# A graph network and mixture-of-experts kernel: expert weights split once, routing factor on activations, output normalised on GpSimd

### Which function is being tuned?

```python
# x (8, 1024, 128), adj (8, 1024, 1024); float32
def gnn(x, adj, mask, weight, ...):             # 5 layers
    A = (adj != 0); h = x
    for l in range(5):
        m = einsum('bnd,de->bne', h, weight[l])
        h = gru_cell(einsum('bij,bid->bjd', A, m), h, ...)
    return h * mask[..., None]

def ffn(x, Wr, br, W1, b1, W2, b2, gamma, beta):  # 8 experts, 2 used by each batch
    rw = softmax(mean(x, axis=1) @ Wr + br)       # then capacity scaling, a second softmax
    top_w, top_i = top_k(rw, 2); top_w = softmax(top_w)
    y = gelu(x @ W1[e] + b1[e]) @ W2[e] + b2[e]   # 128 -> 256 -> 128
    out = sum over the two experts of top_w * y
    return layer_norm(out + x) * gamma + beta

x = x + gnn(layernorm(x), ...)
x = x + ffn(layernorm(x), ...)
```

### What was edited?

The weights of all eight experts are loaded, split into high and low parts and stored to DRAM during the graph layers (two experts for each pair of batches); the expert stage loads the split weights. The second expert's routing factor (relative to the first) goes onto the rounded activations, and the first's onto the copy of the mixture. VectorE no longer normalises the output: GpSimd does, as a multiply and an add with a precomputed shift, and its normalisations in the graph layers and in between take the same form. Beta is added to x1 before it is stored. The order of the loads in the expert stage changes.

```diff
@@ -111,18 +112,28 @@
             pool.wait_ge(step_sem, step)
             nc.gpsimd.tensor_tensor(rstd[:, 0:blocks], rstd[:, 0:blocks], neg_half[:, 0:blocks], ALU.pow).then_inc(done_sem, 1)
 
-        def norm_apply(pool, blocks, src, dst, mv, rstd, stats_sem, stats_count, step_sem, step, done_sem):
-
+        def scale_and_shift(pool, mv, rstd, shift, stats_sem, stats_count, step_sem, step):
+
+            blocks = mv.shape[1]
             pool.wait_ge(stats_sem, stats_count)
             detach(pool)
             nc.gpsimd.tensor_scalar(rstd[:, 0:blocks], mv[:, :, 1], LN_EPS, None, ALU.add).then_inc(step_sem, 1)
-            pool.wait_ge(step_sem, step)
-            nc.gpsimd.tensor_tensor(rstd[:, 0:blocks], rstd[:, 0:blocks], neg_half[:, 0:blocks], ALU.pow).then_inc(step_sem, 1)
+            nc.gpsimd.tensor_scalar(shift[:, 0:blocks], mv[:, :, 0], -1.0, None, ALU.mult).then_inc(step_sem, 1)
             pool.wait_ge(step_sem, step + 1)
             detach(pool)
+            nc.gpsimd.tensor_tensor(rstd[:, 0:blocks], rstd[:, 0:blocks], neg_half[:, 0:blocks], ALU.pow).then_inc(step_sem, 1)
+            pool.wait_ge(step_sem, step + 2)
+            detach(pool)
+            nc.gpsimd.tensor_tensor(shift[:, 0:blocks], shift[:, 0:blocks], rstd[:, 0:blocks], ALU.mult).then_inc(step_sem, 1)
+
+        def norm_apply(pool, blocks, src, dst, mv, rstd, shift, stats_sem, stats_count, step_sem, step, done_sem):
+
+            scale_and_shift(pool, mv, rstd, shift, stats_sem, stats_count, step_sem, step)
+            pool.wait_ge(step_sem, step + 3)
+            detach(pool)
             for k in range(blocks):
-                ins = nc.gpsimd.tensor_scalar(dst[:, k, :], src[:, k, :], mv[:, k, 0:1], rstd[:, k:k + 1],
-                                              ALU.subtract, ALU.mult)
+                ins = nc.gpsimd.tensor_scalar(dst[:, k, :], src[:, k, :], rstd[:, k:k + 1], shift[:, k:k + 1],
+                                              ALU.mult, ALU.add)
             ins.then_inc(done_sem, 1)
...
@@ -387,13 +398,17 @@
 
                         b = 2 * p + lane
                         pool.wait_ge(x1_done, 2 * b + 2)
-                        detach(pool)
-                        pool.dma_start(batch(x1_dram, b), xbuf[lane][:]).then_inc(x1z_stored, 16)
-                        norm_apply(pool, KB, xbuf[lane], z_nat, mv2[lane], rstd, stats_done, number + 1,
-                                   norm_step, 2 * number + 1, ln2_done)
+                        norm_apply(pool, KB, xbuf[lane], z_nat, mv2[lane], rstd, shift, stats_done, number + 1,
+                                   norm_step, 4 * number - 1, ln2_done)
                         pool.wait_ge(ln2_done, b + 1)
                         detach(pool)
                         pool.dma_start(batch(z_dram, b), z_nat[:]).then_inc(x1z_stored, 16)
+                        for h in range(2):
+                            x_half = xbuf[lane][:, hblocks(h), :]
+                            nc.gpsimd.tensor_tensor(x_half, x_half, beta_rep[:], ALU.add).then_inc(xb_step, 1)
+                        pool.wait_ge(xb_step, 2 * b + 2)
+                        detach(pool)
+                        pool.dma_start(batch(x1_dram, b), xbuf[lane][:]).then_inc(x1z_stored, 16)
                         nc.gpsimd.tensor_tensor(z_fold[:], z_nat[:, 0:HK, :], z_nat[:, HK:KB, :], ALU.add).then_inc(fold_step, 1)
                         pool.wait_ge(fold_step, 3 * b + 1)
...
 
+                    def load_expert(p, j):
+
+                        e = 2 * p + j
+                        pool.dma_start(e_raw[j][:, 0, :], W1[e]).then_inc(e_loaded[j], 16)
+                        pool.dma_start(e_raw[j][:, 1, :].rearrange("p (c d) -> p c d", d=D),
+                                       W2.rearrange("e (c p) d -> e p c d", p=P)[e]).then_inc(e_loaded[j], 16)
+
+                    def split_expert(p, j):
+
+                        e = 2 * p + j
+                        pool.wait_ge(e_hi_done, e + 1)
+                        nc.gpsimd.tensor_tensor(e_split[j][:, :, 1, :], e_raw[j][:], exact(e_split[j][:, :, 0, :]),
+                                                ALU.subtract).then_inc(e_lo_done, 1)
+                        pool.wait_ge(e_lo_done, e + 1)
+                        detach(pool)
+                        pool.dma_start(ws_dram[e], exact(e_split[j][:])).then_inc(ws_stored, 16)
+
+                    for j in range(2):
+                        load_expert(0, j)
+                    pool.wait_ge(params_loaded, 96)
                     with pool.Fori(0, PAIRS - 1) as p:
                         for lane in range(2):
                             number = 4 * p + 2 + lane
-                            norm_apply(pool, KB, xn[lane], xn[lane], mv1[lane], rstd, stats_done, number + 1,
-                                       norm_step, 2 * number + 1, ln1_done[lane])
+                            norm_apply(pool, KB, xn[lane], xn[lane], mv1[lane], rstd, shift, stats_done, number + 1,
+                                       norm_step, 4 * number - 1, ln1_done[lane])
                             pool.wait_ge(ln1_done[lane], p + 2)
+                        for j in range(2):
+                            split_expert(p, j)
+                        pool.wait_ge(ws_stored, 32 * p + 32)
+                        for j in range(2):
+                            load_expert(p + 1, j)
                         for lane in range(2):
                             norm_out(p, lane, 4 * p + 4 + lane)
-                    pool.wait_ge(params_loaded, 96)
+                    for j in range(2):
+                        split_expert(PAIRS - 1, j)
+                    pool.wait_ge(ws_stored, 16 * E)
 
...
                             act.wait_ge(h_done, s + 1)
                             nc.scalar.activation(hT_hi[lane][:, half(h)], hT[lane][:, half(h)], ACT.Copy).then_inc(hT_hi_done[lane], 2)
 
+                    def round_expert(p, j):
+
+                        act.wait_ge(e_loaded[j], 32 * p + 32)
+                        detach(act)
+                        nc.scalar.activation(e_split[j][:, :, 0, :], e_raw[j][:], ACT.Copy).then_inc(e_hi_done, 1)
+
                     def pair(p, last):
                         slot(p, 0, 2)
...
                     i, parity = bt
                     for k in range(TOP_K):
                         e = sp.value_load(expert_row[0:1, bass.ds(k * B + number(bt), 1)], min_val=0, max_val=E - 1)
-                        sp.dma_start(w_raw[parity][:, k, 0:F], W1[e]).then_inc(w1_loaded[parity][k], 16)
-                        sp.dma_start(w_raw[parity][:, k, F:2 * F].rearrange("p (c d) -> p c d", d=D),
-                                     W2.rearrange("e (c p) d -> e p c d", p=P)[e]).then_inc(w2_loaded[parity], 16)
+                        sp.dma_start(exact(w_sp[parity][:, k, 0]), ws_dram[e][:, 0]).then_inc(w1_loaded[parity][k], 16)
+                        sp.dma_start(exact(w_sp[parity][:, k, 1]), ws_dram[e][:, 1]).then_inc(w2_loaded[parity][k], 16)
 
                 def refill(bt):
 
                     i, parity = bt
-                    sp.wait_ge(w1_split, 2 * number(bt) + 2)
+                    sp.wait_ge(zt_done, 2 * number(bt) + 2)
                     detach(sp)
-                    sp.wait_ge(w2_split, 2 * number(bt) + 2)
+                    sp.dma_start(z_in[parity][:], batch(z_dram, number(bt) + 2)).then_inc(z_in_loaded[parity], 16)
+                    sp.wait_ge(y_mm, 2 * number(bt) + 2)
+                    detach(sp)
                     gather((i + 1, parity))
-                    sp.wait_ge(zt_done, 2 * number(bt) + 2)
-                    sp.dma_start(z_in[parity][:], batch(z_dram, number(bt) + 2)).then_inc(z_in_loaded[parity], 16)
 
                 def store(bt, h):
-                    sp.wait_ge(out_step, 3 * (2 * number(bt) + h) + 3)
+                    sp.wait_ge(out_step, 2 * (2 * number(bt) + h) + 2)
...
-                    for parity in range(2):
-                        store((i, parity), 0)
-                        refill((i + 1, parity))
-                        store((i, parity), 1)
-                        residuals((i, parity))
-                for i in range(B // 2 - 2, B // 2):
-                    for parity in range(2):
-                        if (i, parity) == LAST_BATCH:
-                            continue
-                        store((i, parity), 0)
-                        store((i, parity), 1)
-                        if i < B // 2 - 1:
-                            residuals((i, parity))
+                    store((i, 0), 0)
+                    store((i, 0), 1)
+                    residuals((i, 0))
+                    refill((i, 1))
+                    store((i, 1), 0)
+                    store((i, 1), 1)
+                    residuals((i, 1))
+                    refill((i + 1, 0))
...
-                def add_beta(bt, h):
+                def finish(bt, h):
+
                     i, parity = bt
```

(164 more changed lines are left out.)

84 lines of the change are left out of this document (30 added, 54 removed).

### What did one profiled run look like?

How to read it: one execution, slowest core, us unless ns; L and a number is a source line. 1 busy time by engine, 2 the same in 40 slices (tenths; PEclk the granted TensorE clock), 3 DMA queues, 4 the chain that set the end, 5 groups by cost and what they waited for, 6 DMA issues and landing times. The chain is left out here.

```text
span 866.1 us, 12669 instructions
## 1 busy us (share of the span) xinstructions
PE 801.3 (93%) x3711; PEld 653.2 (75%) x3711; DVE 662.4 (76%) x1392; ACT 460.1 (53%) x722; POOL 291.3 (34%) x293
## 2 busy tenths in 40 slices
PE   4899999999999999999999999999999978887883
PEld 2688888887788888887888888888888867665662
DVE  5788767778976776888776778866666666899897
ACT  2444444486344445863444468544444327988872
POOL 5226000006870000089500001840000033788886
PEclk9899999999999999999999999999999967999997
DMA  9922223122612223134213221221001028464433
GB/s 304 331 93 86 68 90 108 68 92 68 206 67 91 98 78 115 61 97 157 91 67 109 91 96 55 91 68 37 18 18 36 0 74 230 141 180 142 121 91 92
DMA packets 73375, 89.29 MB, mean 103 GB/s; under 512 B 4404, under 2 KB 57094, under 8 KB 73350
## 3 DMA queue, kind: packets, MB, share of 16 engines
q1 hardware_dynamic: 68870, 76.51, 27.2%
q0 software_dynamic: 2880, 10.49, 4.0%
q10 hardware_dynamic: 1600, 2.00, 0.6%
HBM read 74.44 MB, written 14.55 MB: 103 GB/s over the span
## 5 line engine op out<-in xcount | busy, mean ns | idle before, releaser
L454 PE MATMUL ps_agg<-a_mat,nat_hi 128*128 128x512 f32 x640 | 251.2, 392 | 0.0
L454 PE MATMUL ps_agg<-a_mat,nat_lo 128*128 128x512 f32 x640 | 249.6, 390 | 0.0
L454 PEld LDWEIGHTS ps_agg<-a_mat,nat_hi 128*128 128x128 f32 x640 | 120.6, 188 | 24.9
L454 PEld LDWEIGHTS ps_agg<-a_mat,nat_lo 128*128 128x128 f32 x640 | 120.5, 188 | 24.8
L718 DVE SCALAR_TENSOR_TENSOR cand<-ps_hn,bias_hh,cand 128x512 f32<-128x512 f32 x80 | 60.0, 750 | 74.3 <-ACT cand L604 73.8
L635 ACT ACTIVATE hT_hi<-hT 128x512 fp32r<-128x512 f32 x64 | 40.5, 632 | 139.7 <-DVE hT L760 139.7
L391 POOL DMA_DIRECT2D x_dram<-xbuf x6 | 5.7, 943 | 317.9 <-DVE xbuf L684 317.9
L620 ACT ACTIVATE cand<-cand,bias_ih 128x512 f32<-128x512 f32 x80 | 58.0, 725 | 97.0 <-DVE cand L721 97.0
L604 ACT ACTIVATE cand<-ps_r,bias_rz 128x512 f32<-128x512 f32 x80 | 55.0, 688 | 81.8 <-PE ps_r L472 80.8
L768 DVE TENSOR_TENSOR hT_lo<-hT,hT_hi 128x512 fp32r<-128x512 f32 x64 | 48.1, 752 | 43.8 <-ACT hT_hi L635 43.8
L472 PE MATMUL ps_in<-agg_hi,w_cur 128*128 128x512 f32 x160 | 70.1, 438 | 0.0
(11 more groups left out here) (204 smaller groups left out, 1758.1 us busy)
## 6 DMA issues: line engine op xcount, KB each, us to landing
a_raw<-in_adj_dram SPq DMA_DIRECT2D x52, 512.0 KB, 3.3
w_cur<-wc_dram SPq DMA_DIRECT2D x38, 384.0 KB, 3.6
a_next<-in_adj_dram SPq DMA_DIRECT2D x12, 512.0 KB, 7.1
xn<-in_x_dram SPq DMA_DIRECT2D x8, 512.0 KB, 3.9
xbuf<-in_x_dram POOLq DMA_DIRECT2D x8, 512.0 KB, 4.3
z_in<-z_dram SPq DMA_DIRECT2D x8, 512.0 KB, 4.3
w_raw<-in_L_ffn_W_dram SPq DMA_DIRECT2D x32, 128.0 KB, 2.2
z_res<-z_dram SPq DMA_DIRECT2D x8, 512.0 KB, 4.6
```

What stands on the lines that cost most here:

```text
L454: mm = nc.tensor.matmul(ps_agg[h][:], part[lane][:, k, :], a_mat[lane][:, k, half(h)], start=(k == 0 and part is nat_hi), stop=(k == KB - ...
```

### How long did it take before?

| what | value |
|---|---|
| measured time, median of 3 runs | 868.39 us (865.77 to 869.36) |
| span of the profiled execution | 866.1 us |
| TensorE (PE) busy, whole span | 801.3 us (93%) |
| VectorE (DVE) busy | 662.4 us (76%) |
| ScalarE (ACT) busy | 460.1 us (53%) |
| GpSimd (POOL) busy | 291.3 us (34%) |
| POOL busy, tenths, last 8 of 40 slices | 3 3 7 8 8 8 8 6 |
| PE busy, tenths, same slices | 7 8 8 8 7 8 8 3 |
| DVE busy, tenths, same slices | 6 6 8 9 9 8 9 7 |

### What did the forecast say?

The loop of GpSimd and VectorE in the expert stage was taken to set the pace: about 10 us gained over seven and a half batches, 2 from start and tail, 1 given back in the graph layers; 857 us, range 846 to 878.

### Faster or slower?

The edit cost 1.8% of the run time.

The changed kernel takes 883.95 us (median of 4 runs, 881.76 to 885.27) against 868.26 us before: ratio 1.0183, 95% interval [1.0164, 1.0203]. It is slower by about 16 us. The profiled execution has a span of 881.3 us (before 866.1).

What follows compares the result with a forecast made beforehand.

Steps and rivals of the forecast that it cites:

- 15.4 us for GpSimd: Expert stage: GpSimd's work for one batch after the change, two halves of 7.7 us, taken as the pace.
- later loads of z may hold the stage near 15.5: Expert stage: the later loads of the tokens z may keep a batch at about 15.5 us.
- 7.7 us a half: Expert stage: GpSimd's new work per half, 6.3 us plus four normalising operations of t near 0.35 us; old 8.44.
- multiply-then-add: GpSimd's new normalising operation, four a half: t near 0.35 us, an estimate, against subtract-then-multiply's 0.81.
- hand-offs: Expert stage: about 0.4 us for hand-offs in each of GpSimd's halves.
- gamma: Expert stage: GpSimd's multiplication by gamma counted at 2.28 us in each half.
- The expected 10 us: Expert stage: seven and a half batches gain 1.4 us each, about 10 us.
- A shorter start: Start of the expert stage: shorter; with a shorter tail it adds 2 us of gain.
- The tail: End of the kernel: shorter; with the shorter start it adds 2 us of gain.
- The named other side: Expert stage: multiply-then-add costs 0.81 us, a batch 19.1, kernel loses about 16 us, ending at 884; slower: chance 0.25.

### Why was the prediction wrong?

The forecast was 857 us (846 to 878); measured were 883.95.

- **Main cause: the place of the z load** (z: a batch's normalised tokens). The forecast took the pace of the expert stage from what each engine does in a batch, 15.4 us for GpSimd, and gave a later z load 0.1 us on top ("later loads of z may hold the stage near 15.5"); that is the step that failed. The changed order issues the load only behind the store of GpSimd's second half and two residual loads of 512 KB each, and this closes a circle over two batches: 6.5 to 7.5 us to land (median of a z load before: 4.3), 11 us of work with TensorE at first at the lower clock, 2.4 us of statistics, 15.5 us of GpSimd, 1.8 us of issuing, 37.3 us in the round followed. A batch took 19.1 us, before 16.87; TensorE waited 21.2 us in six batches for z. With the load moved ahead and all else as changed, the kernel took 870.5 us and not 884; with this order alone put into the old kernel it took 885.3 against 866.9. No term of the forecast held the load's own time or the two halves of GpSimd's work that stand one after the other ahead of it. The place of the load in TensorE's program adds to it: TensorE turns the next batch's tokens, and so waits for them, with most of the batch at hand still to do. What turning them later would give, no run shows.

- **GpSimd, the engine the forecast watched, was nearly right but not the limit.** Forecast were 7.7 us a half; after the first batch it took 7.2 to 8.5, and had 2.8 to 3.8 us idle in each batch. The terms were off in both directions: multiply-then-add 0.54 us and not 0.35 (four a half: 0.75 us more), hand-offs about 1.0 us and not 0.4, gamma 1.3 us and not 2.28. The direction was right: in the routing stage, beside VectorE's same work, multiply-then-add took 0.455 us where subtract-then-multiply took 0.806.

- **The expected 10 us would not have been there anyway.** With the z load moved ahead GpSimd has no pause, and five batches in a row take 16.4 us each, 0.5 below the old 16.87: 2.6 us in all. That GpSimd sets that pace is shown by leaving its multiplication by gamma out as well: a batch fell to 14.1 us and the kernel to 855.7. So 1.0 us a batch of the forecast gain was the difference between 7.7 and 8.2 us a half. The batch ahead of those five took 20.2 us; TensorE, working on it, still waited 3.6 us for the third batch's tokens, which are loaded behind other stores. No run moved that load.

- **"A shorter start" was a longer one.** The first gelu of the expert stage came 4.0 us later. About 1.4 us had been lost by the end of the last graph layer, 1.0 in the chain of statistics after it, where TensorE now waits for GpSimd's shift, and 1.6 in the routing and the first loads, where beta additions on GpSimd hold VectorE up (without them the way from the start of the routing to the first weight load takes 6.4 us instead of 7.8; before, 6.1). The 1.4 us stay open: single runs scatter, and the old kernel with only the z load moved ended its unchanged graph layers 2.1 us earlier than the kernel before; but five of the six profiled runs with the changed graph layers ended them 1.3 to 2.2 us later than it (the sixth 0.5 earlier), so a real cost is not ruled out. The tail, which the forecast also called shorter, was: from the start of GpSimd's last addition to the end 8.2 us, before 11.2.

- **The named other side came out at the measured number, 884 us, by luck.** Its 19.1 us a batch stand on 0.81 us for multiply-then-add and on GpSimd as the limit; neither was the case.

### What carries over to other kernels?

When a change reorders loads on one queue, follow each load to the wait ahead of it on that queue and write down the whole circle, from the load to the use, through every engine, back to the store that releases the next load; its length over the number of batches it spans is a bound like any engine's busy time. A load that needs only its own free buffer should not be issued behind a store that needs the last result. And the time of an operation, read while another engine runs, may hold a wait.

### What did the runs show of the hardware that was not expected?

The multiplication by gamma was no slow operation. VectorE's and GpSimd's timelines in the kernel before, 837.5 to 841 us, and the last multiplication:

```profile
...
837.70 1.28 DVE L1210 TENSOR_TENSOR g_lo<-act_out,g_hi 128x512 fp32r<-128x512 f32 x2
...
```

```profile
...
837.85 2.28 POOL L1007 TENSOR_TENSOR res<-res,gamma_all 128x512 f32<-128x512 f32 x1 [0.94 <-DVE res L1232]
840.21 1.28 POOL L1010 TENSOR_TENSOR res<-res,x_res 128x512 f32<-128x512 f32 x1
...
853.13 1.66 POOL L1007 TENSOR_TENSOR res<-res,gamma_all 128x512 f32<-128x512 f32 x1 [0.94 <-DVE res L1232]
...
```

VectorE's two subtractions with both inputs in SBUF run from 837.70 to 838.98; GpSimd's multiplication begins at 837.85 and ends at 840.13, 1.15 us after them, and the addition after it, of the same size, takes 1.28 us. Beside the last of the fourteen multiplications stands one such subtraction only (852.97 to 853.65): it takes 1.66 us and ends 1.14 us after the subtraction. In the changed kernel, where GpSimd's own normalisation and not VectorE's releases it, the multiplication took 1.31 us on average. So it had been waiting inside its row. (Gamma was also copied out to full size there; but the old kernel's additions of beta, spread in the same way as its gamma, took 1.28 us, so that is not the cause.) The other way round, VectorE's scaling of 8x8 took 1.04 us beside GpSimd's additions and 0.22 without them. The Trainium skill (page "SBUF — State Buffer", section "SBUF: two separate sides") says that VectorE and GpSimd share a port pair as an exclusive lock, and that a VectorE instruction with two SBUF inputs contends with a GpSimd instruction that reads SBUF; the multiplication's row agrees with it. The same page of the Trainium skill (section "Who interferes with whom") counts the cast and the scaling by a scalar among the operations that can take the pair when their operands meet its conditions, which would fit the scaling's row; which mode VectorE ran in, no run here shows.

After a wait of 3.4 us TensorE's granted clock was 0.52 for 3.4 us. Some six matmuls at 0.43 us instead of 0.23, and a group of four transposes at 1.11 us instead of 0.60, make the wait about 1.7 us dearer than it reads.
